# Expert steps fed by indirect gathers from staged token rows, in place of a scatter into slots

## The diff under test

The normalised-to-be rows of all tokens (residual stream, mean, reciprocal deviation: 194 words) are written by three plain transfers to `rows` in DRAM in token order, as soon as the second layer norm's numbers are there. The list of which token lies in which slot is found by TensorE: nine products, each of a 128x128 one-hot with 24 columns, twelve of token row + 1 and twelve of probability, masked by the step to which the token belongs. VectorE builds these operands, and turns the result into `slot_row`. GpSimd then gathers each step's 128 rows from `rows`, one indirect transfer for each of the twelve steps: eight ahead, and one more after each store. The scatter, its zero fill, the read back, the 18 products of 196 columns and their two copies are gone. `xg` is zeroed once by ScalarE, so that empty slots hold zeros.

```diff
@@ sync @@
-            sp.wait_ge(pool_s, P_FILL)
-            sp.dma_start(slots.rearrange("(t p) c -> p t c", p=128),
-                         fill.unsqueeze(1).to_broadcast([128, STEPS, PAYW])).then_inc(filled, 16)
+            sp.wait_ge(p_ready, len(P_PARTS))
...
-            sp.wait_ge(scattered, 16 * NT)
-            sl = slots.rearrange("(t p) c -> p t c", p=128)
-            sp.dma_start(xg[:, BY_PE:BY_PE + 2, :], sl[:, BY_PE:BY_PE + 2, :]).then_inc(slots_in0, 16)
-            sp.dma_start(xg[:, BY_PE + 2:STEPS, :], sl[:, BY_PE + 2:STEPS, :]).then_inc(slots_in1, 16)
+            sp.wait_ge(rstd_ready, 5)
+            staging = rows.rearrange("(b n) c -> b n c", n=N)
+            for t in range(2):
+                half = slice(t * B // 2, (t + 1) * B // 2)
+                sp.dma_start(staging[half, 1:N, :].rearrange("b (h w) c -> b h (w c)", w=SIDE),
+                             pay[:, t * SIDE:(t + 1) * SIDE, :].rearrange("p w c -> p (w c)")).then_inc(staged, 16)
+            sp.dma_start(staging[:, 0, :], pay[0:B, NT - 1, :]).then_inc(staged, 16)
@@ gpsimd @@
-            pool.wait_ge(dest_ready, 1)
-            pool.wait_ge(filled, 16)
-            for j in range(NT):
-                n = 128 if j < NT - 1 else B
-                pool.indirect_dma_start(out=slots, out_offset=bass.IndirectOffsetOnAxis(ap=dest[0:n, j:j + 1], axis=0),
-                                        in_=pay[0:n, j, :], in_offset=None, bounds_check=SLOTS - 1,
-                                        oob_is_err=False).then_inc(scattered, 16)
+            pool.wait_ge(staged, 16 * 3)
+            pool.wait_ge(xg_zero, 1)
+            pool.wait_ge(rows_ready, 1)
+
+            def gather(t):
+
+                pool.indirect_dma_start(out=xg[:, t, :], out_offset=None, in_=rows,
+                                        in_offset=bass.IndirectOffsetOnAxis(ap=slot_row[:, t:t + 1], axis=0),
+                                        bounds_check=T - 1, oob_is_err=False).then_inc(gathered[t], 16)
...
+            AHEAD = 8
+            for t in range(AHEAD):
+                gather(t)
             for t in range(STEPS):
                 store(t, t % 2)
+                if t + AHEAD < STEPS:
+                    gather(t + AHEAD)
@@ tensor, after warm(28) @@
-            fill_slots(0, range(NT))
-            fill_slots(1, range(4))
+            pe.wait_ge(pick_ready, 2)
+            for j in range(NT):
+                w = 128 if j < NT - 1 else B
+                pe.wait_ge(to_slot_ready, j + 1)
+                mm = pe.matmul(ps[:, 2, 0:2 * STEPS], to_slot[0:w, j, :], pick[0:w, j].rearrange("p k s -> p (k s)"),
+                               start=j == 0, stop=j == NT - 1)
+            mm.then_inc(picked_psum, 1)
...
             turn_tokens(0)
-            fill_slots(1, range(4, NT))
             pe.wait_ge(table_ready, 1)
@@ vector @@
-            v.tensor_copy(dest[:, :], n9[1][:, :]).then_inc(dest_ready, 1)
...
-            one_hot(0)
+            then(v.tensor_scalar(step_base[:, :], n9[1][:, :], -63.75, MAGIC_128, ALU.add, ALU.add))
+            then(v.tensor_scalar(step_base[:, :], step_base[:, :], MAGIC_128, None, ALU.subtract))
+
+            def per_step(ap):
+                return ap.unsqueeze(2).to_broadcast([128, NT, STEPS])
+
+            def one_hot(tiles):
+                for j in tiles:
+                    v.tensor_scalar(to_slot[:, j, :], slot_idx[:, :], step_base[:, j:j + 1], n9[1][:, j:j + 1], ALU.add,
                                     ALU.is_equal).then_inc(to_slot_ready, 1)
+            then(v.tensor_tensor(in_step[:, :, :], per_step(step_base[:, :]),
+                                 step_128[:, :].unsqueeze(1).to_broadcast([128, NT, STEPS]), ALU.is_equal))
+            v.tensor_tensor(pick[:, :, 0, :], in_step[:, :, :], per_step(row_1[:, :]), ALU.mult).then_inc(pick_ready, 1)
+            v.tensor_tensor(pick[:, :, 1, :], in_step[:, :, :], per_step(p_token[:, :]), ALU.mult).then_inc(pick_ready, 1)
+            one_hot(range(NT))
             then(v.tensor_tensor(ends[:, :], starts[:, :], tiles[:, :], ALU.add))
-
             then(v.tensor_tensor(te[:, :, :], ends[:, :].unsqueeze(1).to_broadcast([128, 2 * STEPS, E]),
                                  te_idx[:, :].unsqueeze(2).to_broadcast([128, 2 * STEPS, E]), ALU.is_le))
+            v.wait_ge(picked_psum, 1)
+            then(v.tensor_scalar(empty[:, :], ps[:, 2, 0:STEPS], 0.0, float(NO_ROW), ALU.is_equal, ALU.mult))
+            v.scalar_tensor_tensor(out=slot_row.bitcast(I32), in0=ps[:, 2, 0:STEPS], scalar=-1.0, in1=empty[:, :],
+                                   op0=ALU.add, op1=ALU.add).then_inc(rows_ready, 1)
             then(v.tensor_reduce(te_idx[:, :], te[:, :, :], AX.X, ALU.add))
             v.tensor_scalar(unit_expert[:, :], te_idx[:, :], float(E - 1), None, ALU.min).then_inc(table_ready, 1)
-            one_hot(1)
+            v.tensor_copy(p_slot[:, :], ps[:, 2, STEPS:2 * STEPS]).then_inc(p_slot_ready, 1)
...
             def normalise(t):
 
+                v.wait_ge(gathered[t], 16)
@@ scalar @@
+            act.wait_ge(qi_ready, 3)
+            act.activation(xg.rearrange("p t c -> p (t c)"), magic_c.to_broadcast([128, STEPS * PAYW]), ACT.Copy,
+                           scale=0.0).then_inc(xg_zero, 1)
             act.wait_ge(lg_max, 1)
...
             first_weights(0)
-            def slots_out(t):
-                act.wait_ge(xg0_psum, t + 1)
-                act.copy(xg[:, t, :], ps[:, 2 + t, 0:PAYW]).then_inc(xg0_ready, 1)
-
-            slots_out(0)
             tokens_out(0)
-            slots_out(1)
             first_weights(1)
             tokens_out(1)
```

More of the change, by code:

```diff
@@ L65, in vit_tower @@
     STEPS = -(-UNITS // 2)
-    SLOTS = STEPS * 128
     REST = C - 128
-    BY_PE = 2
-    COL_P, COL_ROW, COL_MEAN, COL_RSTD = C, C + 1, C + 2, C + 3
-    PAYW = C + 4
+    COL_MEAN, COL_RSTD = C, C + 1
+    PAYW = C + 2
+    MAGIC_128 = 128.0 * MAGIC
     NO_ROW = 4 * T
@@ L78, in sem @@
             return ctx.enter_context(nc.semaphore(name))
-        slots = nc.dram_tensor("slots", (SLOTS, PAYW), F32, kind="Internal").ap()
+        rows = nc.dram_tensor("rows", (T, PAYW), F32, kind="Internal").ap()
         w1_sb = sb("w1_sb", [128, E, F])
@@ L162, in vit_tower @@
         o += STEPS
-        to_slot = [part(area_a, o + NT * 128 * i, [NT, 128]) for i in range(BY_PE)]
-        o += BY_PE * NT * 128
+        to_slot = part(area_a, o, [NT, 128])
+        o += NT * 128
+        in_step = part(area_a, o, [NT, STEPS])
+        o += NT * STEPS
+        pick = part(area_a, o, [NT, 2, STEPS])
+        o += NT * 2 * STEPS
         ROUTING = o
@@ L174, in vit_tower @@
         b2_rows = part(area_c, 2304, [E, C])
-        fill = part(area_c, 2304 + E * C, [PAYW])
         head_mask = small[:, 0:6]
@@ L226, in vit_tower @@
         e8 = [sb(f"e8_{i}", [128, E]) for i in range(4)]
-        dest = sb("dest", [128, NT], U32)
+        row_1, p_token, step_base = (sb(n, [128, NT]) for n in ("row_1", "p_token", "step_base"))
+        step_128, p_slot, empty = (sb(n, [128, STEPS]) for n in ("step_128", "p_slot", "empty"))
         te_idx = sb("te_idx", [128, 2 * STEPS])
@@ L261, in vit_tower @@
             "oq_ready", "proj_scale_ready", "proj_psum", "proj_ready", "qi_ready", "qi_psum", "h2_ready"))
[L262 to L266, removed]
+        lg_max, ex_ready, hot_ready, rank_psum, pick_ready, table_ready = (sem(n) for n in (
+            "lg_max", "ex_ready", "hot_ready", "rank_psum", "pick_ready", "table_ready"))
+        staged, xg_zero = sem("staged"), sem("xg_zero")
+        gathered = [sem(f"gathered{t}") for t in range(STEPS)]
+        to_slot_ready, picked_psum, rows_ready, p_slot_ready, xg_ready, xgt_psum, xgt_ready = (sem(n) for n in (
+            "to_slot_ready", "picked_psum", "rows_ready", "p_slot_ready", "xg_ready", "xgt_psum", "xgt_ready"))
         w1_odd_ready, w1_ends_ready, w2_odd_ready, g1_psum, g_ready, ht_psum, h_ready, g2_psum, y_b_done, y_done, stored, stored1 = (sem(n) for n in (
@@ L299, in vit_tower @@
         GH = 4
-        CONSTS = 21
-        P_FILL = 1
+        CONSTS = 22
         W_TBANK = 6
@@ L428, in _ @@
             mark(pool.iota(te_idx[:, :], [[1, 2 * STEPS]], base=0, channel_multiplier=0,
+                           allow_small_or_imprecise_dtypes=True))
+            mark(pool.iota(step_128[:, :], [[128, STEPS]], base=0, channel_multiplier=0,
                            allow_small_or_imprecise_dtypes=True))
@@ L471, in _ @@
                 pool.partition_all_reduce(gout, gin, 128, RMAX).then_inc(all_max, 1)
-            pool.wait_ge(p_ready, len(P_PARTS))
-            pool.memset(fill, 0.0).then_inc(pool_s, 1)
             pool.wait_ge(stat_ready, 4)
@@ L493, in store @@
                 pool.wait_ge(y_done, t + 1)
-                if t in (0, BY_PE):
-                    pool.wait_ge(rows_ready, 1 + t // BY_PE)
```

(30 more changed lines are left out.)

## What the kernel has to compute

```python
def _L0_ffn_ref(x, Ws, bs, W1, b1, W2, b2):
    xt = x.reshape(-1, d)                                  # 1088 x 192
    probs = jax.nn.softmax(xt @ Ws + bs, axis=-1)          # 8 experts
    routes = jnp.argmax(probs, axis=-1)
    prob_max = jnp.max(probs, axis=-1)
    h = gelu(einsum('td,edf->etf', xt, W1) + b1[:, None, :])   # F = 768
    y = einsum('etf,efd->etd', h, W2) + b2[:, None, :]
    out = jnp.take_along_axis(y, routes[None, :, None], axis=0)[0]
    return (out * prob_max[:, None]).reshape(b, s, d)
h = h + _L0_ffn_ref(_layernorm(h), ...)
```

## The kernel as it stood

| what | before |
|---|---|
| time, median of 3 (lowest, highest) | 225.63 us (225.4, 227.47) |
| the profiled execution's own time, its span | 226.49 us, 224.4 us |
| TensorE busy | 175.2 us (78%) |
| VectorE busy | 170.3 us (76%) |
| ScalarE busy | 133.8 us (60%) |
| GpSimd busy | 46.7 us (21%) |
| chain that ended last, by engine | PE 54%, DVE 25%, ACT 10%, DMA 4% |
| TensorE first products, L783 and L785 | x48 each, 499 ns mean |
| TensorE second products, L805 and L807 | x144 each, 327 ns mean |

### One profiled run, no edit

How to read it: one execution, slowest core, us unless ns; L and a number is a source line. 1 busy time by engine, 2 the same in 40 slices (tenths; PEclk the granted TensorE clock), 3 DMA queues, 4 the chain that set the end, 5 groups by cost and what they waited for, 6 DMA issues and landing times.

```text
span 224.4 us, 4407 instructions
## 1 busy us (share of the span) xinstructions
PE 175.2 (78%) x1552; PEld 137.9 (61%) x1552; DVE 170.3 (76%) x439; ACT 133.8 (60%) x192; POOL 46.7 (21%) x71
## 2 busy tenths in 40 slices
PE   2999999997999652597937030988799999999960
PEld 2899996656999552496933030963565666666640
DVE  2588669997899899999979898835666676776640
ACT  0637854757699999966128312045767777777410
POOL 7413921700000000000000003375011122211111
PEclk9999999998555555569755555799999999999997
DMA  6979991002993000000019930022600000001000
GB/s 231 305 263 308 260 258 24 0 0 67 338 326 115 0 1 0 3 0 0 3 63 298 404 153 1 19 72 66 179 9 18 17 20 19 1 18 40 19 6 0
DMA packets 16789, 22.03 MB, mean 98 GB/s; under 512 B 1951, under 2 KB 15968, under 8 KB 16384
## 3 DMA queue, kind: packets, MB, share of 16 engines
q1 hardware_dynamic: 13616, 19.31, 27.6%
q0 software_dynamic: 992, 1.69, 2.3%
q10 hardware_dynamic: 2160, 0.75, 1.5%
HBM read 18.86 MB, written 3.24 MB: 98 GB/s over the span
## 4 chain that ended last, share of the span: by engine, by line
PE 54%; DVE 25%; ACT 10%; DMA 4%; issue 3%; POOL 1%; ACTq 1%; DVEq 0%; POOLq 0%
PE ps L805 10%; PE ps L543 7%; PE ps L783 7%; PE ps L650 5%; DMA area_d<-in_L_tok_W_dram 4%; PE ps L778 4%; PE ps L793 4%; ACT area_d L1467 3%; DVE small L936 3%; DVE small L937 3%; PE ps L636 3%; DVE small L931 2%; DVE small L932 2%; PE ps L685 2%; PE ps L763 2%
## 5 line engine op out<-in xcount | busy, mean ns | idle before, releaser
L1279 DVE TENSOR_TENSOR area_a<-ps,area_d 64x384 f32<-64x384 f32 x48 | 26.6, 555 | 8.5 <-PE ps L785 7.4
L805 PE MATMUL ps<-w_sb,area_a 128*64 x144 | 25.5, 327 | 2.0 <-issue 1.1
L807 PE MATMUL ps<-area_c,area_a 128*64 128x192 f32 x144 | 25.5, 327 | 0.0
L805 PEld LDWEIGHTS ps<-w_sb,area_a 128*64 128x64 f32 x144 | 19.6, 137 | 8.3 <-issue 6.1
L496 POOL DMA_INDIRECT out_dram<-area_a x12 | 11.7, 972 | 54.2 <-DVE area_a L1294 54.2
L668 PE MATMUL ps<-identb,area_a 96*102 96x96 bf16 x128 | 11.4, 264 | 11.7 <-ACT area_d L1467 9.5
L807 PEld LDWEIGHTS ps<-area_c,area_a 128*64 128x64 f32 x144 | 19.6, 137 | 0.0
L668 PEld LDWEIGHTS ps<-identb,area_a 96*102 96x102 bf16 x128 | 10.3, 179 | 12.8 <-ACT area_d L1467 9.9
L785 PE MATMUL ps<-area_a 128*64 128x384 f32 x48 | 18.1, 499 | 0.0
L783 PE MATMUL ps<-w_sb,area_a 128*64 x48 | 18.0, 499 | 0.0
L593 PE MATMUL ps<-w_sb,w_t 96*96 96x512 bf16 (+1 forms) x108 | 17.5, 313 | 0.0
(11 more groups left out here) (244 smaller groups left out, 438.9 us busy)
## 6 DMA issues: line engine op xcount, KB each, us to landing
w_sb<-in_L_ffn_W_dram SPq DMA_DIRECT2D x6, 768.0 KB, 9.5
area_a<-in_x_dram SPq DMA_DIRECT2D x2, 1536.0 KB, 10.2
w_sb<-in_L_ffn_W_dram SPq DMA_DIRECT2D x2, 1536.0 KB, 12.6
area_d<-in_L_ffn_b_dram SPq DMA_DIRECT2D x1, 3072.0 KB, 15.6
w_rest<-in_L_ffn_W_dram SPq DMA_DIRECT2D x2, 768.0 KB, 15.5
slots<-area_c SPq DMA_DIRECT2D x1, 1176.0 KB, 7.5
area_a<-slots SPq DMA_DIRECT2D x1, 784.0 KB, 4.6
area_c<-in_L_ffn_b_dram SPq DMA_DIRECT2D x1, 768.0 KB, 9.1
```

Source lines behind the costliest of these rows:

```text
L805: pe.matmul(ps[unit(0), Y_BANK, 0:C], h_t[k][:, f, unit(0)], w2_sb[:, even, f, :], start=f == 0, stop=f == FC - 1)
L807: mm = pe.matmul(ps[unit(1), Y_BANK, 0:C], h_t[k][:, f, unit(1)], w2_odd[k][:, f, :], start=f == 0, stop=f == FC - 1)
L1279: v.tensor_tensor(g_sb[k][unit(u), a * FH:(a + 1) * FH], ps[unit(u), 2 * k + a, 0:FH], b1_rows[unit(u), e[u], a * FH:(a + 1) * FH], ALU.ad ...
```

## A guess before measuring

The twelve steps were taken as bound by TensorE, busy from 168 us on. A first product 0.7 us late plus 2.1 us for the clock made 2.8 us, 228.4 us; predicted 228.3 us, range 225.9 to 230.2.

## Measured

Slower: a run takes 1.6% more time than it did.

| what | before | after |
|---|---|---|
| median of the timed runs (lowest, highest) | 226.39 us (225.4, 227.47), 4 runs | 230.11 us (228.49, 231.29), 4 runs |
| ratio after to before, 95% interval | | 1.0159 (1.0113 to 1.0205) |
| profiled execution: its time, its span | 226.49 us, 224.4 us | 230.88 us, 229.1 us |
| mean granted clock of TensorE over the span | 0.819 | 0.794 |
| TensorE, VectorE, ScalarE, GpSimd busy | 175.2, 170.3, 133.8, 46.7 us | 173.7, 169.5, 135.3, 50.3 us |

The kernel became slower by 1.6%. TensorE has 1.5 us less busy time and yet the span is 4.7 us longer, so the loss is in when work runs and at which clock, not in how much of it there is.

The account below looks back on a forecast made before the run.

Parts of the forecast that it names:

- Where it acts: Start of the expert loop: only when the loop gets going can move; TensorE is full afterwards, so nothing is regained.
- The clock, 2.1 us predicted: First product of step 0, which lasted 2.2 us: TensorE loses its work ahead, so 1.2 GHz there, 2.1 us more.
- The late start of the first product, 0.7 us predicted: First expert product of step 0: starts at about 152.1 us instead of 151.41, 0.7 us late.
- the time from the slot numbers to the row list: Routing ahead of the gathers: slot numbers at about 142.5 us, row list ready near 146.5.
- the one-hots: VectorE, from the slot numbers on: nine one-hots take 1.85 us, as in the kernel before.
- the five operations ahead: VectorE, ahead of the one-hots: five small added operations, an estimated 1.0 us.
- the tail behind the last one-hot: Behind the one-hots: the small list products and two operations on their result, about 1.0 us.
- The steps behind the list: Row list to first product: gather begins 1.0 us later, lands 2.4 to 3.3 us after its start, near 150.5 us.
- three steps of 0.4 us: Between first gather's landing and first product: normalise, transpose and copy, 0.4 us each, bringing the product to about 152.1 us.
- The strongest way out: Loop start: clock stays up, gather lands in 2.4 us, giving 225.7 us; chance of within 1% was 0.36.
- Hidden, as said: ScalarE's first weight copy: expert table 1.6 us later moves it to 148.4 us, ending just before the gather lands.
- Scatter, fill and read back: Old way of bringing rows to slots, removed by the change: said to be off the path.

## Looking back

### Why the prediction was right, and which term was too small

**Main cause.** The change takes the dense work from TensorE just ahead of the expert loop. TensorE then sits idle for 4.82 us while the first rows are gathered, its granted clock is 0.50 (1.2 GHz) when the first expert product of step 0 begins, and that product lasts 4.25 us where it had lasted 2.25. The kernel went from 226.39 to 230.11 us, a ratio of 1.0159. Dummy products on TensorE in that gap, with nothing else altered, brought the product back to 2.25 us in the profiled execution and the kernel's median from 229.08 to 227.22 us (ratio to the kernel before 1.0043, from 1.0167); five of the ten executions gained about 3 us, five nothing. Counted from the moment at which routing has given each token its slot number, the first expert product of step 1 came after 15.40 us in a profiled execution without dummies, 13.07 with them, and 12.23 in the kernel before: so 2.3 us are the clock's, in that product and the transposes beside it, 0.8 us the later arrival of the first rows, and a further 0.4 us lies behind that point and is not explained. Where the same dummies ended 2.96 us before the next work (with the list products in bf16 beside them), the clock fell again, the product took 4.24 us and the ratio was 1.0142. Sixty dummies, released in six groups by the events that lead to the product, kept the clock up in the profiled execution and gave 227.92 us, a ratio of 1.0076 (1.0029 to 1.0123).

**Where it acts.** The prediction said that only the start of the loop can move, as TensorE is full afterwards. That held but for 0.4 us. From the first product of step 1 (the second first product) to the end of the span go 69.7 us before (224.4 - 154.66) and 70.2 us after (229.1 - 158.93), and 70.1 in the execution with 40 dummies (224.3 - 154.22), so this part is not the clock's.

**The clock, 2.1 us predicted.** Measured 2.0 us in the first product (4.25 against 2.25), and 0.25 us more in each of the two transposes around it (0.69 against 0.44 us); the prediction left those out, and 2.3 us in all reach the next step. The prediction had the clock fall because TensorE loses its work. That is what one of the two profiled executions of the changed kernel shows: 1.00 during the list products, 0.85 on average in the microsecond from 145, 0.50 from 146, with TensorE idle from 144.62 to 149.44 us. In the other the clock had not risen before the gap, with TensorE at work from 139.29 to 147.56 us, so there was nothing to lose, and the gap only left it low. The Trainium skill, TensorE: Matmul & The Clock Gate, Part 1, says that a TensorE that has been idle runs at half its clock until it has been busy again. The first of these executions agrees. In the other the work before the gap, 8 us of it, did not bring the clock up; it came back only after the first product (0.50 from 148 to 158 us, 0.90 from 158 to 160).

**The late start of the first product, 0.7 us predicted: the step that was mis-sized.** Counted from the slot numbers, the first product began after 10.01 us in the profiled execution with the clock up at the list products, and 11.71 in the one with it down, against 8.98 before: 1.0 and 2.7 us late, so 0.7 was too low for either. The term at fault is the time from the slot numbers to the row list, for which the prediction had 4.0 us (142.5 to 146.5). With the clock up it took 4.52: the one-hots lasted 2.39 us, not the 1.85 of the kernel before, as each took 0.34 us instead of 0.28 in the new form, which adds a number per token where the old one added a constant; the five operations ahead took 1.1 us and the tail behind the last one-hot 1.0, both as predicted. With the clock down it took 6.23, and there the tail was 2.7 us: the weight loads of the nine list products filled 4.04 of the 4.13 us that TensorE needed for them, and VectorE waited 1.87 us. The prediction had called these products small. The steps behind the list were right: 1.0 us to the first gather, 2.85 us from its start to the normalise (3.0 predicted), and 1.6 us from there to the first product. This last the prediction described as three steps of 0.4 us, which are 1.2, but its times, 150.5 to 152.1, hold 1.6; by the terms as it names them the first product would have been between 0.3 us early and 0.6 us late, so the 0.7 is not their sum. With the products in bf16 the list came after 4.98 us, not 6.23, but the work that this needs on VectorE costs 0.46 us against the fp32 list with the clock up (4.52), and the kernel took 229.84 us, no less than unedited.

**The sum.** In the profiled execution with the clock up at the list products, the second first product came 15.40 us after the slot numbers, not 12.23, so 3.2 us late, and the stretch behind it is 0.4 us longer (226.1 - 155.98 = 70.1, against 69.7): 3.6 us, or 1.6% of 225. The changed kernel measured 1.0159 and, timed a second time, 1.0167. The 2.8 us of the prediction were short by the mis-sized term, the transposes and the 0.4 us at the end. The forecast was 228.3 us and 230.11 was measured, 0.09 us inside the upper end of the range; 0.8 of these 1.8 us are not the change's, as the forecast was worked out from 225.63 us for the kernel before, which came to 226.39 with a further execution.

**The strongest way out.** A clock that stays up and a gather in 2.4 us would have given 225.7 us. The gathers landed in 2.3 to 2.8 us in the first profiled execution of the changed kernel and in 2.1 to 3.6 in the second, and in neither was the clock up at the first product. Where dummies had it up, what was left was a first product 0.9 us late (9.93 and 9.92 against 8.98 us), which is the price of the list and the gather against the fills, and a ratio of 1.0043 or 1.0076.

**Hidden, as said.** The expert table came later and ScalarE's first weight copies ended at 151.52 us, 0.4 us before VectorE began to normalise the first gathered rows (151.89). Scatter, fill and read back were off the path as the prediction had it; taking them away gave nothing that can be seen.

**Open.** How often the clock is still down at the list products is not known: the changed kernel's executions run from 228.2 to 231.3 us, and two of them have a profile. Why dummies help in only some executions is not known either. The slot numbers themselves came at 142.43 us in the one profile of the kernel before and at 140.58 and 141.82 in the two after; whether the change moves them cannot be told from that. What the 0.4 us at the end are was not tried.

### What to carry to other kernels

Before work is taken from TensorE, look at what runs behind it: where a gap opens (4.82 us here, 2.96 us in one run), the next products may start at 1.2 GHz, and that can cost more than the removed work was worth (here 2.0 us in one product). A product is not small because it has few columns: nine fp32 products of 24 columns, each with its own 128x128 operand to load, kept pace at 2.4 GHz with the one-hots that feed them (2.43 us for 2.39), and took 4.13 us at 1.2 GHz. A fixed number of dummy products is an unsure bridge, as its length depends on the clock: 40 took 2.41 us where the clock was up throughout and 4.03 where it fell as they began. Groups released by the events that lead to the real work reached it in the one execution that was looked at, but by time they were no better (1.0076 against 1.0043).

### What was not expected of the hardware

The same kernel gets its clock at different points. In one execution of the changed kernel TensorE was busy from 139.29 to 147.56 us with no gap of 1 us, and the clock was 0.50 throughout; in another it rose between 142 and 143 us, and fell between 145 and 146, within 1.4 us of the last list product (ended at 144.62). It can also fall while TensorE is at work: in the execution with 40 dummies it was 1.00 from 143 to 145 us, fell to 0.50 by 146 and was back at 1.00 from 149, and TensorE was busy for 6.00 of the 6.00 us from 143 to 149. With the list products in bf16 and 40 dummies behind them it held for over 2 us of idle time (from 147.98 to after 150 us). The Trainium skill, TensorE: Matmul & The Clock Gate, Part 1, says that the activity monitor runs free of the kernel, so that the same kernel gets its faster clock at a different point from run to run; the two profiles of the same kernel agree, and with them go 2.43 and 4.13 us for the same nine products.
